# Selective scan: rows of B and C copied to all partitions by transfers instead of TensorE, deeper rings, and six of sixteen delta·u·B products on GpSimd

## The chip, the cores and the metric

The kernel runs on one core of one Trainium2 chip. The metric is the time of one execution in microseconds on the device. A profiled execution gives a trace: for each engine the start and length of its instructions, and what ended each idle stretch. The engines are PE (TensorE, the matrix unit; its weight loads are listed as PEld), DVE (VectorE), ACT (ScalarE), POOL (GpSimd) and SP (SyncE, which here only starts transfers).

## What is computed

Four blocks follow one another over a sequence of 4096 tokens of width 256: a selective state space layer (a "mixer"), an adapter, attention, and a mixture of experts. The change touches the mixer only. With 512 inner channels (d) and 16 states (n) per channel:

```python
xz = x @ W_in.T
xp, z = jnp.split(xz, 2, axis=-1)
u = silu(causal_conv4(xp) + conv_b)                # per channel
x_dbl = u @ W_x.T
dlt, Bm, Cm = jnp.split(x_dbl, [dt_rank, dt_rank + n], axis=-1)
delta = softplus(dlt @ W_dt.T + b_dt)
A = -jnp.exp(A_log)
deltaA = jnp.exp(einsum('bld,dn->bldn', delta, A))
dBu = einsum('bld,bln,bld->bldn', delta, Bm, u)
def step(state, inp):
    dA_t, dBu_t, C_t = inp
    state = dA_t * state + dBu_t
    return (state, einsum('bdn,bn->bd', state, C_t))
y = scan(step) + u * D_param
y = y * silu(z)
return y @ W_out.T
```

B and C have one value for each token and state, the same for all channels. The kernel holds channels on partitions and tokens along the free axis, so every row of B and of C (16 each, 512 tokens of float32 at a time) has to stand on all 128 partitions.

## The kernel before

**Shapes and loops.** The 4096 tokens are taken in NC = 8 chunks of TC = 512. The 512 channels are ND = 4 blocks of 128 partitions. The 16 states are NG = 4 groups of GN = 4. A chunk of the scan is therefore Q = 16 groups q = 4·d + g, each of four states. A tile of a group is 128 x 2048 float32.

**First stage, `mixer_front`** (lines 83 to 318): per chunk PE projects (L183), DVE convolves (L276, L280), ACT makes the silus, PE makes dlt, B and C in one product `p_x` (L192), and then delta follows. ACT copies `dlt` out of `p_x` (L237), PE makes `p_dt` from it (L198), and ACT goes through absolute value, relu, exponential and logarithm (L246 to L254). For B and C, `p_x` is split into three bfloat16 parts that add up to the float32 value: ACT writes the high part (L236), DVE the rest (L288), ACT the middle (L240, L242), DVE the low part (L291). The parts stay in `bc_parts` on chip. u, delta and silu(z) go to HBM. GpSimd builds at the start a matrix of ones and zeros, `sel` (L137, L142).

**Second stage, `mixer_scan`** (lines 330 to 609). For each group q, in this order:

- The product h = delta·u·B: on DVE (L537, from `p_du` in PSUM and `rep` in SBUF) for g = 0, 1, 2 and on GpSimd (L427, `product`) for g = 3, three groups ahead of its use.
- ACT makes exp(delta·A) for each of the four states into a ring of RD = 3 PSUM tiles `p_dA` (L485).
- DVE scans, four instructions (L544), in place in h, a ring of RH = 4.
- GpSimd multiplies by C into `hC`, a ring of RA = 2 (L437).
- PE adds the four states of `hC` into `p_y` with an identity (L592).
- Small steps: GpSimd makes du = delta·u once per block (L418), ACT copies it to the one PSUM tile `p_du` (L472) and keeps the last state (L477), DVE multiplies `p_y` by silu(z) (L555, `epilogue`), SP stores that and loads u, delta and silu(z) of the next chunk (`store`, `load`, L390 to L395).

**Rows of B and C.** PE spreads each row over the partitions by a product of `sel` with `bc_parts` (L580, `spread`) and ACT copies it from PSUM to `rep` (L467, `copy_reps`): 32 rows of 512 per chunk, in the last slots of one chunk (AHEAD) and the first two of the next (BEHIND).

Each engine has its own program, written out by hand; it runs in that order, and semaphores tie the engines. ACT's program is a row of slots, one for each q: four exponentials, the row copies that are due, the state of q − 1, and the copy of du at the end of a block.

Of the kernel before, what the change touches and what calls it, by code (L numbers as in the profile page):

```python
# [12 lines left out]
F32 = mybir.dt.float32  # L13
# [69 lines left out]
def mixer_front(nc, S, D, keep):  # L83
# [4 lines left out]
    bc_parts = keep["bc_parts"]  # L88
    with Mem(nc) as m:
# [10 lines left out]
        bc_rest = m.sb("s1_bc_rest", [2 * NS, TC])  # L100
        bc_mid = m.sb("s1_bc_mid", [2 * NS, TC], BF16)
# [15 lines left out]
        hi_ready, rest_ready, mid_ready, low_ready = S("hi_ready"), S("rest_ready"), S("mid_ready"), S("low_ready")  # L117
# [11 lines left out]
        ident, sel = keep["ident"], keep["sel"]  # L129
        cleared, ident_ready, sel_cleared, sel_step = S("cleared"), S("ident_ready"), S("sel_cleared"), S("sel_step")  # L130

        with nc.Block() as block:
            @block.gpsimd
            def _(pool):

                set_identity(pool, ident, cleared, ident_ready)
                pool.memset(sel[:], 0.0).then_inc(sel_cleared, 1)  # L137
                pool.wait_ge(sel_cleared, 1)
                for part in range(3):

                    pool.wait_ge(sel_step, part)
                    pool.affine_select(out=sel[:], in_=sel[:], compare_op=ALU.not_equal, fill=1.0,  # L142
                                       base=-2 * NS * part, pattern=[[-1, 2 * NS], [0, P]],
                                       channel_multiplier=1).then_inc(sel_step, 1)

            @block.sync
            def _(sp):
                prime(sp, [dlt_ready, rest_ready, xdbl_ready, dt_ready, low_ready, delta_ready, *z_out, *u_out, *delta_out])
# [7 lines left out]
                with sp.Fori(0, NC) as c:  # L156
                    for d in range(ND):
                        sp.wait_ge(z_ready, c * ND + (Z0 + d + 1))
                        sp.dma_start(D["sz"][d * P:(d + 1) * P, bass.ds(c * TC, TC)], sz[:, d, :]).then_inc(z_out[d], 16)
                        sp.wait_ge(u_ready, c * ND + (U0 + d + 1))  # L160
                        sp.dma_start(D["u"][d * P:(d + 1) * P, bass.ds(c * TC, TC)], u[:, d, :]).then_inc(u_out[d], 16)
                    for d in range(ND):
                        sp.wait_ge(delta_ready, PRIMED + c * ND + (d + 1))
                        sp.dma_start(D["delta"][d * P:(d + 1) * P, bass.ds(c * TC, TC)],
                                     delta[:, d, :]).then_inc(delta_out[d], 16)

                for d in range(ND):
# [5 lines left out]
            def _(pe):  # L173
# [38 lines left out]
            def _(act):  # L212
# [20 lines left out]
                def delta_of(c):  # L233
                    act.wait_ge(xdbl_ready, PRIMED + c + 1)
                    act.wait_ge(dt_ready, PRIMED + c * ND)
                    nc.scalar.copy(bc_parts[0:2 * NS, bass.ds(c * TC, TC)], p_x[0:2 * NS, :]).then_inc(hi_ready, 1)  # L236
                    nc.scalar.copy(dlt[:], p_x[2 * NS:2 * NS + RK, :]).then_inc(dlt_ready, 1)  # L237
                    act.wait_ge(rest_ready, PRIMED + c + 1)
                    act.wait_ge(low_ready, PRIMED + c)
                    nc.scalar.copy(bc_mid[:], bc_rest[:]).then_inc(mid_ready, 1)  # L240
                    act.wait_ge(mid_ready, c + 1)
                    nc.scalar.copy(bc_parts[2 * NS:4 * NS, bass.ds(c * TC, TC)], bc_mid[:])  # L242
# [27 lines left out]
            def _(dve):  # L270
# [59 lines left out]
def mixer_scan(nc, S, D, keep):  # L330
# [4 lines left out]
    bc_parts = keep["bc_parts"]  # L335
# [3 lines left out]
    RH, RA, RP, RD = 4, 2, 2, 3  # L339
    POOL_G = (3,)  # L340
    DVE_G = [g for g in range(NG) if g not in POOL_G]
    REP_ORDER = [("B", 0), ("B", 1), ("C", 0), ("B", 2), ("C", 1), ("B", 3), ("C", 2), ("C", 3)]
    AHEAD = {13: [0], 14: [1, 2], 15: [3, 4]}
    BEHIND = {0: [5, 6], 1: [7]}
    FIRST = {0: [3, 4], 1: [5, 6], 2: [7]}
    with Mem(nc) as m:
# [11 lines left out]
        sel = keep["sel"]  # L358
# [3 lines left out]
        p_du = m.ps("s2_p_du", [P, 1, TC])  # L362
        p_rep = [m.ps(f"s2_p_rep{i}", [P, TC]) for i in range(RP)]
# [4 lines left out]
        rep_mm, rep_ready = S("rep_mm"), S("rep_ready")  # L368
# [5 lines left out]
        SUM0, YZ0, DBU0 = RA, 2, 1  # L374
        NB = len(DVE_G)


        def dbu_count(c, d, g):
            return c * (ND * NB) + (d * NB + sum(x <= g for x in DVE_G) + DBU0)

        def reps_done(kind, g):
            return RP + (REP_ORDER.index((kind, g)) + 1) * GN

        with nc.Block() as block:
            @block.sync
            def _(sp):
# [11 lines left out]
                for d in range(ND):  # L398
# [14 lines left out]
            def _(pool):  # L413
# [6 lines left out]
                def product(c, q):  # L420
# [4 lines left out]
                    if d == 0:  # L425
                        pool.wait_ge(rep_ready, c * (2 * NS) + reps_done("B", g))
# [3 lines left out]
                def chunk(c, last):  # L430
                    for q in range(Q):
                        d, g = divmod(q, NG)
                        if d == 0:
                            pool.wait_ge(rep_ready, c * (2 * NS) + reps_done("C", g))
# [8 lines left out]
                        if (q + 3) % NG in POOL_G and q + 3 < Q:  # L443
# [9 lines left out]
            def _(act):  # L453
                def copy_reps(c, part, wait_c):

                    kind, g = REP_ORDER[part]
                    if wait_c is not None and kind == "B":
                        if g in POOL_G:
                            act.wait_ge(pool_dbu, wait_c * (ND * len(POOL_G)) + ND * len(POOL_G))
                        else:  # L460
                            act.wait_ge(dbu_ready, dbu_count(wait_c, ND - 1, g))
                    elif wait_c is not None:
                        act.wait_ge(hc_ready, wait_c * Q + (RH + Q - NG + g + 1))
                    for j in range(GN):
                        k = part * GN + j
                        act.wait_ge(rep_mm, c * (2 * NS) + (k + 1))
                        nc.scalar.copy(rep[:, "BC".index(kind), g * GN + j, :], p_rep[k % RP][:]).then_inc(rep_ready, 1)  # L467

                def copy_du(c, d):
                    act.wait_ge(du_ready, c * ND + (d + 1))  # L470
                    act.wait_ge(dbu_ready, dbu_count(c, d, -1))
                    nc.scalar.copy(p_du[:, 0, :], du[:, d, :]).then_inc(du_copied, 1)  # L472
# [6 lines left out]
                def slot(c, q, ahead, first):  # L479
# [3 lines left out]
                    for n in range(GN):  # L483
                        act.wait_ge(scanned, c * (Q * GN) + max(q * GN + n + 1, RD))
                        nc.scalar.activation(p_dA[(q * GN + n) % RD][:], delta[:, d, :], ACT.Exp,  # L485
                                             scale=A[:, d, g * GN + n:g * GN + n + 1]).then_inc(da_ready, 1)
                    if first:
                        for part in FIRST.get(q, ()):
                            copy_reps(c, part, None)
                    else:  # L490
                        for part in BEHIND.get(q, ()):
                            copy_reps(c, part, c - 1)
                    if ahead:
                        for part in AHEAD.get(q, ()):
                            copy_reps(c + 1, part, c)
# [9 lines left out]
                act.sem_inc(rep_ready, RP)  # L505
# [5 lines left out]
                for part in range(3):  # L511
                    copy_reps(0, part, None)
                copy_du(0, 0)
                for q in range(Q):
                    slot(0, q, True, True)
                with act.Fori(1, NC - 1) as c:
                    for q in range(Q):
                        slot(c, q, True, False)
                for q in range(Q):
                    slot(NC - 1, q, False, False)  # L520

            @block.vector
            def _(dve):
                def chunk(c, first):
                    for q in range(Q):
                        d, g = divmod(q, NG)
                        hb = h[q % RH]
                        if g in POOL_G:
                            dve.wait_ge(pool_dbu, c * (ND * len(POOL_G)) + (d * len(POOL_G) + POOL_G.index(g) + 1))
                        else:  # L530
                            if g == 0:
                                dve.wait_ge(du_copied, c * ND + (ND + d + 1))
                            if d == 0:
                                dve.wait_ge(rep_ready, c * (2 * NS) + reps_done("B", g))
# [37 lines left out]
            def _(pe):  # L572
                def spread(c, part):

                    kind, g = REP_ORDER[part]
                    for j in range(GN):
                        k = part * GN + j
                        row = "BC".index(kind) * NS + g * GN + j
# [17 lines left out]
                def chunk(c, last):  # L596
                    for q in range(Q):
                        add_states(c, q)
                        if not last:
                            for part in {10: [0], 11: [1, 2], 12: [3, 4], 13: [5, 6], 14: [7]}.get(q, ()):  # L600
                                spread(c + 1, part)
# [3 lines left out]
                for part in range(len(REP_ORDER)):  # L605
                    spread(0, part)
# [1497 lines left out]
def finish(nc, S, D, keep):  # L2104
# [69 lines left out]
    "sz": ((DI, L), F32), "u": ((DI, L), F32), "delta": ((DI, L), F32), "yz": ((DI, L), F32),  # L2174
# [103 lines left out]
```

## Time and profile before

| what | us |
|---|---|
| median of three runs (3661.98 to 3669.22) | 3665.67 |
| the profiled execution's own time | 3673.04 |
| its span, first to last instruction | 3671.3 |
| `mixer_front` in it | 0 to about 270 |
| `mixer_scan` in it | about 273 to 1200 |
| all that follows, not touched | about 1200 to 3671 |

Everything up to 1200 us belongs to the two stages of the change. The stages follow each other behind a barrier, so a stage that ends earlier brings all that follows forward by as much. The sums below are made against the profiled execution.

### The profile page before, as it was taken

The page shows a single profiled execution, that of the slowest core. Times are in us where ns is not written, and L with a number is a line of the kernel's source. Part 1 is how long each engine was busy: PE and PEld are TensorE (multiplying, and loading weights), DVE is VectorE, ACT ScalarE, POOL GpSimd, SP SyncE. Part 2 cuts the span into 40 slices and gives each one's busy share as a digit, 9 for nine tenths or more (in the row PEclk, how much of TensorE's full clock was granted, in tenths as well). Part 3 has the DMA queues.
Part 4 walks back from the last instruction along what each step waited for, and adds up shares of the span by engine and source line. Part 5 has one row for each costly group of instructions (what it writes and reads, how often), then busy time and mean ns, then how long its engine had stood idle before and what let it go on. Part 6 is the DMA issues. An engine that isn't in the chain of part 4 may idle for free. (4 is left out here: it accounts for less than half of the span.)

```text
span 3671.3 us, 46840 instructions
## 1 busy us (share of the span) xinstructions
PE 3077.8 (84%) x13688; PEld 1278.8 (35%) x13689; DVE 2755.7 (75%) x5005; ACT 1999.9 (54%) x4033; POOL 1095.7 (30%) x880
## 2 busy tenths in 40 slices
PE   7866777777776769899999999999999998729993
PEld 2222222232222645322333333333332322616662
DVE  6668889999999446988888988898886755523335
ACT  6765555555554114556776777777777766202221
POOL 1007778988889003310002100111000012240003
PEclk8777888888888989999999999999999999759997
DMA  3221111111110415400011000100000000641113
GB/s 128 96 109 58 34 34 34 34 46 34 34 34 20 146 45 147 115 13 7 7 33 33 11 8 20 40 13 11 13 11 3 3 4 11 237 155 32 31 34 101
DMA packets 150428, 181.83 MB, mean 50 GB/s; under 512 B 33922, under 2 KB 110980, under 8 KB 149876
## 3 DMA queue, kind: packets, MB, share of 16 engines
q1 hardware_dynamic: 143748, 157.85, 14.1%
q0 software_dynamic: 6512, 21.89, 1.7%
q8 instruction: 86, 1.41, 0.2%
q14 instruction: 82, 0.67, 0.1%
HBM read 106.16 MB, written 73.14 MB: 49 GB/s over the span
## 5 line engine op out<-in xcount | busy, mean ns | idle before, releaser
L1453 ACT ACTIVATE xt<-s_p 128x512 f32<-128x512 f32 (+3 forms) x2304 | 1115.1, 584 | 482.6 <-PE s_p L1349 480.9
L1475 DVE TENSOR_REDUCE s_mx<-s_p 128x1 f32<-128x512 f32 x1792 | 1096.2, 679 | 169.0 <-PE s_p L1338 168.7
L1338 PE MATMUL s_p<-s_ks,s_qs 96*128 96x512 bf16 (+3 forms) x2304 | 821.2, 365 | 37.6 <-DVE s_mx L1475 29.1
L1349 PE MATMUL s_p<-s_qs,s_ks 99*128 99x512 bf16 (+3 forms) x2304 | 821.0, 365 | 20.0 <-ACT xt L1453 10.6
L592 PE MATMUL s_p_y<-s_hC,ident 128*128 128x512 f32 x1024 | 553.5, 694 | 148.4 <-POOL s_hC L437 148.1
L544 DVE TENSOR_TENSOR_SCAN s_h<-s_p_dA,s_state,s_h 128x512 f32<-128x512 f32 x512 | 615.2, 1264 | 29.1 <-ACT s_p_dA L485 17.5
L437 POOL TENSOR_TENSOR s_hC<-s_h,s_rep 128x2048 f32<-128x2048 f32 x128 | 577.5, 4517 | 153.8 <-PE s_p_y L592 86.8
L1304 POOL TENSOR_SCALAR_AFFINE_SELECT xt<-xt 128x128 f32<-128x128 f32 x512 | 149.6, 292 | 1446.3 <-ACT xt L1453 1421.6
L485 ACT ACTIVATE s_p_dA<-s_delta,s_A 128x512 f32<-128x512 f32 x512 | 346.7, 690 | 358.5 <-DVE s_h L544 357.2
L1368 PE MATMUL s_p_oT<-xt,s_v 128*17 128x512 f32 (+3 forms) x4608 | 515.9, 564 | 0.0
L1338 PEld LDWEIGHTS s_p<-s_ks,s_qs 96*128 96x128 bf16 x2304 | 223.0, 97 | 526.6 <-DVE s_mx L1475 301.9
L592 PEld LDWEIGHTS s_p_y<-s_hC,ident 128*128 128x128 f32 x1024 | 221.4, 223 | 461.3 <-issue 249.2
L1349 PEld LDWEIGHTS s_p<-s_qs,s_ks 99*128 99x128 bf16 x2304 | 222.3, 97 | 343.2 <-ACT xt L1453 233.3
L1470 DVE CUSTOM_DVE_ANT_0 s_p<-s_p,s_mask 128x128 f32<-128x128 f32 (+3 forms) x512 | 235.3, 521 | 84.6 <-PE s_p L1338 84.0
L537 DVE TENSOR_TENSOR s_h<-s_p_du,s_rep 128x2048 f32<-128x2048 f32 x96 | 217.8, 2268 | 40.6 <-ACT s_state L477 26.6
L580 PE MATMUL s_p_rep<-bc_parts,sel 96*128 (+1 forms) x256 | 101.9, 434 | 117.0 <-ACT s_rep L467 94.6
L1368 PEld LDWEIGHTS s_p_oT<-xt,s_v 128*17 128x17 f32 x4608 | 106.8, 97 | 253.2 <-issue 146.3
L2044 ACT COPY expert_in<-s_p_h 128x512 f32<-128x512 f32 x39 | 22.8, 585 | 299.0 <-PE s_p_h L1993 299.0
L467 ACT COPY s_rep<-s_p_rep 128x512 f32<-128x512 f32 x256 | 136.9, 586 | 25.3 <-PE s_p_rep L580 25.1
L1993 PE MATMUL s_p_h<-w,expert_in 128*128 x312 | 149.2, 602 | 0.5 <-issue 0.5
L427 POOL TENSOR_TENSOR s_h<-s_du,s_rep 128x2048 f32<-128x2048 f32 x32 | 144.9, 4527 | 2.4 <-ACT s_rep L467 2.4
L2011 PE MATMUL s_p_y<-w,expert_in 128*128 x624 | 144.2, 383 | 1.1 <-ACT expert_in L2052 1.1
(223 smaller groups left out, 2590.7 us busy)
## 6 DMA issues: line engine op xcount, KB each, us to landing
qk<-s_ks SPq DMA_DIRECT2D x66, 128.0 KB
sz<-s_sz SPq DMA_DIRECT2D x32, 256.0 KB, 2.5
u<-s_u SPq DMA_DIRECT2D x32, 256.0 KB, 2.8
delta<-s_delta SPq DMA_DIRECT2D x32, 256.0 KB, 2.0
s_delta<-delta SPq DMA_DIRECT2D x32, 256.0 KB, 3.5
s_u<-u SPq DMA_DIRECT2D x32, 256.0 KB, 4.0
s_sz<-sz SPq DMA_DIRECT2D x32, 256.0 KB, 4.3
yz<-s_yz SPq DMA_DIRECT2D x32, 256.0 KB, 2.3
```

The costliest lines, as they stand in the source:

```text
L437: pool.tensor_tensor(hC[q % RA][:], h[q % RH][:], rep[:, 1, g * GN:(g + 1) * GN, :], ALU.mult).then_inc(hc_ready, 1)
L485: nc.scalar.activation(p_dA[(q * GN + n) % RD][:], delta[:, d, :], ACT.Exp, scale=A[:, d, g * GN + n:g * GN + n + 1]).then_inc(da_ready, 1)
L537: nc.vector.tensor_tensor(hb[:], p_du[:].to_broadcast([P, GN, TC]), rep[:, 0, g * GN:(g + 1) * GN, :], ALU.mult).then_inc(dbu_ready, 1)
L544: nc.vector.tensor_tensor_scan(hb[:, n, :], p_dA[k % RD][:], hb[:, n, :], state[:, d, at:at + 1], ALU.mult, ALU.add).then_inc(scanned, 1)
L592: mm = nc.tensor.matmul(p_y[d % 2][:], ident[:], hC[q % RA][:, n, :], start=False, stop=g == NG - 1 and n == GN - 1)
L1304: pool.affine_select(out=pt[j % RPQ][:, hh, x * P:(x + 1) * P], in_=pt[j % RPQ][:, hh, x * P:(x + 1) * P], compare_op=ALU.is_ge, fill=0.0, ...
L1338: mm = nc.tensor.matmul(p[:, 0:w], qs[0:SR, q_slot(ph), hh * TC + i * P:hh * TC + (i + 1) * P], ks[0:SR, k_slot(G, kc), hh * TC:hh * TC + ...
L1349: nc.tensor.matmul(p_2[k % R2B][:, off:TC], ks[0:SR + 3, k_slot(G, g), hh * TC + x * P:hh * TC + (x + 1) * P], qs[0:SR + 3, q_slot(ph), hh ...
L1368: mm = nc.tensor.matmul(p_oT[hh * 32:hh * 32 + VC, off:TC], v[:, 4 * g + x, G * GH + hh, :], pt[j % RPQ][:, hh, off:TC], start=g == 0 and ...
L1453: nc.scalar.activation(pt[j % RPQ][:, hh, off:TC], p_2[k % R2B][:, off:TC], ACT.Exp, scale=DH ** -0.5).then_inc(exp_ready, 1)
L1470: nc.vector.tensor_tensor_reduce(out=p_1[n % R1B][:, 0:w], in0=p_1[n % R1B][:, 0:w], in1=mask1[:, TC - w:TC], scale=1.0, scalar=NEG, op0=A ...
L1475: nc.vector.reduce_max(mx[:, ph % 2, hh * 4 + i, kc:kc + 1], p_1[n % R1B][:, 0:w], AXX).then_inc(s1_taken, 1)
```

## The change

- `mixer_front`: the split into three parts is gone, and `sel` with it. ACT copies dlt first, then B and C as float32 into `bc`, and SP stores that to a new HBM tensor of 32 x 4096.
- `mixer_scan`: `spread` and `copy_reps` are gone. `load_rep` starts one transfer for each group of four rows of B or C, which reads them from HBM for all 128 partitions (a source step of 0) into `rep`, 1 MB each, eight per chunk. SP starts those of chunk 0, between the loads of its first and its second block. ACT starts those of the later chunks, in the slots where it copied rows.
- Rings: `hC` from 2 to 4 tiles, `p_dA` from 3 to 4, `p_du` from 1 to 2. The PSUM comes from the two `p_rep` tiles.
- The product is GpSimd's for q = 3, 5, 7, 11, 13, 15 and DVE's for the other ten.

The core of the diff:

```diff
-    RH, RA, RP, RD = 4, 2, 2, 3
-    POOL_G = (3,)
...
-    AHEAD = {13: [0], 14: [1, 2], 15: [3, 4]}
-    BEHIND = {0: [5, 6], 1: [7]}
...
+    RH, RA, RD, RU = 4, 4, 4, 2
+    POOL_Q = (3, 5, 7, 11, 13, 15)
+    DVE_Q = [q for q in range(Q) if q not in POOL_Q]
+    REP_ORDER = [("B", 0), ("B", 1), ("B", 3), ("C", 0), ("B", 2), ("C", 1), ("C", 2), ("C", 3)]
+    AHEAD = {13: [("B", 0)], 14: [("B", 1), ("C", 0)], 15: [("B", 2), ("B", 3), ("C", 1)]}
+    BEHIND = {0: [("C", 2)], 1: [("C", 3)]}
...
+        def load_rep(eng, c, kind, g):
+            rows = "BC".index(kind) * NS + g * GN
+            eng.dma_start(rep[:, "BC".index(kind), g * GN:(g + 1) * GN, :],
+                          D["bc"][rows:rows + GN, bass.ds(c * TC, TC)].unsqueeze(0).to_broadcast([P, GN, TC])
+                          ).then_inc(rep_in[kind, g], 16)
...
-                for d in range(ND):
+                load(0, 0)
+                for kind, g in REP_ORDER:
+                    load_rep(sp, 0, kind, g)
+                for d in range(1, ND):
                     load(0, d)
...
-                        if (q + 3) % NG in POOL_G and q + 3 < Q:
+                        if q + 3 in POOL_Q:
                             product(c, q + 3)
...
-                    for j in range(GN):
-                        k = part * GN + j
-                        act.wait_ge(rep_mm, c * (2 * NS) + (k + 1))
-                        nc.scalar.copy(rep[:, "BC".index(kind), g * GN + j, :], p_rep[k % RP][:]).then_inc(rep_ready, 1)
+                def next_rep(c, kind, g):
+
+                    if kind == "B":
+                        if pool_count(0, Q - NG + g):
+                            act.wait_ge(pool_dbu, pool_count(c - 1, Q - NG + g))
+                        act.wait_ge(dbu_ready, dbu_count(c - 1, ND - 1, g))
+                    else:
+                        act.wait_ge(hc_ready, (c - 1) * Q + (RH + Q - NG + g + 1))
+                    load_rep(act, c, kind, g)
...
-                        if g in POOL_G:
-                            dve.wait_ge(pool_dbu, c * (ND * len(POOL_G)) + (d * len(POOL_G) + POOL_G.index(g) + 1))
+                        if q in POOL_Q:
+                            dve.wait_ge(pool_dbu, pool_count(c, q))
...
-                        pe.wait_ge(rep_ready, c * (2 * NS) + (k + 1))
-                        nc.tensor.matmul(p_rep[k % RP][:], sel[:, row, :], bc_parts[:, bass.ds(c * TC, TC)],
-                                         start=True, stop=True).then_inc(rep_mm, 1)
```

GpSimd in the scan, the last chunk's groups 0 to 8, before. `s_hC` is the product with C, `s_h` the product with B, `s_du` is delta·u:

```order
L437 TENSOR_TENSOR s_hC<-s_h,s_rep 128x2048
L427 TENSOR_TENSOR s_h<-s_du,s_rep 128x2048
L437 TENSOR_TENSOR s_hC<-s_h,s_rep 128x2048
L418 TENSOR_TENSOR s_du<-s_delta,s_u 128x512
L437 TENSOR_TENSOR s_hC<-s_h,s_rep 128x2048 x3
L427 TENSOR_TENSOR s_h<-s_du,s_rep 128x2048
L437 TENSOR_TENSOR s_hC<-s_h,s_rep 128x2048
L418 TENSOR_TENSOR s_du<-s_delta,s_u 128x512
L437 TENSOR_TENSOR s_hC<-s_h,s_rep 128x2048 x3
```

The same stretch now:

```order
L426 TENSOR_TENSOR s_hC<-s_h,s_rep 128x2048
L416 TENSOR_TENSOR s_h<-s_du,s_rep 128x2048
L426 TENSOR_TENSOR s_hC<-s_h,s_rep 128x2048
L407 TENSOR_TENSOR s_du<-s_delta,s_u 128x512
L426 TENSOR_TENSOR s_hC<-s_h,s_rep 128x2048
L416 TENSOR_TENSOR s_h<-s_du,s_rep 128x2048
L426 TENSOR_TENSOR s_hC<-s_h,s_rep 128x2048 x2
L416 TENSOR_TENSOR s_h<-s_du,s_rep 128x2048
L426 TENSOR_TENSOR s_hC<-s_h,s_rep 128x2048
L407 TENSOR_TENSOR s_du<-s_delta,s_u 128x512
L426 TENSOR_TENSOR s_hC<-s_h,s_rep 128x2048 x3
```

Each half of a chunk has three products on GpSimd instead of two; the one that stood for q = 7 behind group 4 has company behind group 2, for q = 5.

ACT at the end of chunk 0, slots 13 to 15, before:

```order
L485 ACTIVATE s_p_dA<-s_delta,s_A 128x512 x4
L467 COPY s_rep<-s_p_rep 128x512 x4
L477 COPY s_state<-s_h 128x4
L485 ACTIVATE s_p_dA<-s_delta,s_A 128x512 x4
L467 COPY s_rep<-s_p_rep 128x512 x8
L477 COPY s_state<-s_h 128x4
L485 ACTIVATE s_p_dA<-s_delta,s_A 128x512 x4
L467 COPY s_rep<-s_p_rep 128x512 x8
L477 COPY s_state<-s_h 128x4
L472 COPY s_p_du<-s_du 128x512
```

And now, the same slots:

```order
L469 ACTIVATE s_p_dA<-s_delta,s_A 128x512 x4
L357 DMA s_rep<-bc 128x4x512
L461 COPY s_state<-s_h 128x4
L469 ACTIVATE s_p_dA<-s_delta,s_A 128x512 x4
L357 DMA s_rep<-bc 128x4x512 x2
L461 COPY s_state<-s_h 128x4
L469 ACTIVATE s_p_dA<-s_delta,s_A 128x512 x4
L357 DMA s_rep<-bc 128x4x512 x3
L461 COPY s_state<-s_h 128x4
L456 COPY s_p_du<-s_du 128x512
```

Four copies, eight and eight have become one transfer start, two and three, at the same places between the exponentials and the copy of the state.

## Rows read from the trace of the kernel before

**Rows 1.** Busy time by stretch, scan chunk (busy us, PE's granted clock, DMA share, GB/s)

```profile
core 0: us, PE busy (x) PEld busy (x) DVE busy (x) ACT busy (x) POOL busy (x), PEclk, DMA share, GB/s
864.00:980.00 116.00, 86.99 (x177) 33.98 (x178) 108.60 (x83) 66.36 (x122) 95.43 (x25) 0.85 0.12 36
```

**Rows 2.** DVE timeline at a chunk's end (start, length, engine, line, idle before)

```profile
721.00 4.81 DVE L544 TENSOR_TENSOR_SCAN s_h<-s_p_dA,s_state,s_h 128x512 f32<-128x512 f32 x4
725.73 2.27 DVE L537 TENSOR_TENSOR s_h<-s_p_du,s_rep 128x2048 f32<-128x2048 f32 x1
728.12 4.81 DVE L544 TENSOR_TENSOR_SCAN s_h<-s_p_dA,s_state,s_h 128x512 f32<-128x512 f32 x4
732.84 0.67 DVE L555 TENSOR_TENSOR s_yz<-s_p_y,s_sz 128x512 f32<-128x512 f32 x1
735.38 4.81 DVE L544 TENSOR_TENSOR_SCAN s_h<-s_p_dA,s_state,s_h 128x512 f32<-128x512 f32 x4 [1.87 <-ACT s_p_dA L485]
743.77 2.29 DVE L537 TENSOR_TENSOR s_h<-s_p_du,s_rep 128x2048 f32<-128x2048 f32 x1 [3.59 <-ACT s_state L477]
...
765.72 4.80 DVE L544 TENSOR_TENSOR_SCAN s_h<-s_p_dA,s_state,s_h 128x512 f32<-128x512 f32 x4
770.88 2.29 DVE L537 TENSOR_TENSOR s_h<-s_p_du,s_rep 128x2048 f32<-128x2048 f32 x1 [0.36 <-ACT s_p_du L472]
...
856.43 2.29 DVE L537 TENSOR_TENSOR s_h<-s_p_du,s_rep 128x2048 f32<-128x2048 f32 x1 [3.59 <-ACT s_state L477]
```

**Rows 3.** GpSimd timeline, a stretch in which it does not wait

```profile
647.11 4.51 POOL L427 TENSOR_TENSOR s_h<-s_du,s_rep 128x2048 f32<-128x2048 f32 x1
651.58 4.51 POOL L437 TENSOR_TENSOR s_hC<-s_h,s_rep 128x2048 f32<-128x2048 f32 x1
656.04 1.28 POOL L418 TENSOR_TENSOR s_du<-s_delta,s_u 128x512 f32<-128x512 f32 x1
657.27 13.49 POOL L437 TENSOR_TENSOR s_hC<-s_h,s_rep 128x2048 f32<-128x2048 f32 x3
670.70 4.54 POOL L427 TENSOR_TENSOR s_h<-s_du,s_rep 128x2048 f32<-128x2048 f32 x1
```

**Rows 4.** Waits in the scan: who waited for whom (us, times, longest)

```profile
POOL s_hC L437 <- PE s_p_y L592: 86.8, 39, 7.6
POOL s_hC L437 <- DVE s_h L544: 66.9, 26, 12.2
```

**Rows 5.** One line's durations, min/median/max ns: DVE's product

```profile
L537 DVE TENSOR_TENSOR s_h<-s_p_du,s_rep x96: 2260/2265/2292, 285.5 to 1176.4; 128x2048 f32<-128x2048 f32 x96
```

**Rows 6.** First stage's timeline, one chunk's start of delta

```profile
132.50 0.57 ACT L236 CAST bc_parts<-s_p_x 32x512 f32 x1 [3.14 <-PE s_p_x L192]
133.10 0.58 ACT L237 COPY s_dlt<-s_p_x 16x512 f32<-16x512 f32 x1
...
133.73 2.87 PE L198 MATMUL s_p_dt<-s_dlt,s_w_dt 16*128 16x512 f32 x4 [1.43 <-ACT s_dlt L237]
...
135.98 0.62 ACT L240 CAST s_bc_mid<-s_bc_rest 32x512 bf16<-32x512 f32 x1 [2.31 <-DVE s_bc_rest L288]
...
137.35 0.69 ACT L246 ACTIVATE s_absv<-s_p_dt,s_vecs 128x512 f32<-128x512 f32 x1
...
143.76 16.25 PE L183 MATMUL s_p_proj<-s_xT,s_w_in 128*128 x32
...
163.78 0.57 ACT L236 CAST bc_parts<-s_p_x 32x512 f32 x1 [3.14 <-PE s_p_x L192]
```

**Rows 7.** DMA issues over the span (KB each, median us to landing)

```profile
s_yz<-yz SPq DMA_DIRECT2D x8, 1024.0 KB, 5.6
...
w<-in_w SPq DMA_DIRECT2D x8, 1024.0 KB, 12.1
```

**Rows 8.** Stretches with several large loads at once (granted clock, DMA share, GB/s)

```profile
1206.00:1208.00 2.00, 0.50 1.06 371
1208.00:1210.00 2.00, 0.50 1.06 380
```

**Rows 9.** Timelines at the scan's two ends

```profile
279.32 1.26 POOL L418 TENSOR_TENSOR s_du<-s_delta,s_u 128x512 f32<-128x512 f32 x1 [262.40 <-DMA s_sz<-sz]
...
285.53 2.29 DVE L537 TENSOR_TENSOR s_h<-s_p_du,s_rep 128x2048 f32<-128x2048 f32 x1 [8.79 <-ACT s_p_du L472]
...
1197.28 0.69 DVE L555 TENSOR_TENSOR s_yz<-s_p_y,s_sz 128x512 f32<-128x512 f32 x1 [8.37 <-PE s_p_y L592]
```

**Rows 10.** PE timeline in the scan: one group of eight matmul records, two groups

```profile
666.33 3.70 PE L592 MATMUL s_p_y<-s_hC,ident 128*128 128x512 f32 x8 [0.77 <-POOL s_hC L437]
...
679.75 9.40 PE L592 MATMUL s_p_y<-s_hC,ident 128*128 128x512 f32 x16 [5.24 <-POOL s_hC L437]
```

**Rows 11.** SP's transfer starts, two of 1 MB and one that waited longest

```profile
1201.37 0.50 SPq L703 DMA_DIRECT2D s_yz<-yz  x1
...
1203.14 1.29 SPq L705 DMA_DIRECT2D s_xin<-in_x  x1
```

More of the change, by code:

```diff
@@ L136, in _ @@
                 set_identity(pool, ident, cleared, ident_ready)
[L137 to L144, printed above, removed]
             @block.sync
             def _(sp):
-                prime(sp, [dlt_ready, rest_ready, xdbl_ready, dt_ready, low_ready, delta_ready, *z_out, *u_out, *delta_out])
+                prime(sp, [dlt_ready, bc_ready, bc_out, xdbl_ready, dt_ready, delta_ready, *z_out, *u_out, *delta_out])
                 x_from = D["xT"].rearrange("(k p) n -> p k n", p=P)
@@ L235, in delta_of @@
                     act.wait_ge(dt_ready, PRIMED + c * ND)
[L236 removed]
                     nc.scalar.copy(dlt[:], p_x[2 * NS:2 * NS + RK, :]).then_inc(dlt_ready, 1)
[L238 to L242, printed above, removed]
+                    act.wait_ge(bc_out, PRIMED + c * 16)
+                    nc.scalar.copy(bc[:], p_x[0:2 * NS, :]).then_inc(bc_ready, 1)
                     act.wait_ge(delta_ready, PRIMED + c * ND)
@@ L361, in mixer_scan @@
         p_dA = [m.ps(f"s2_p_dA{i}", [P, TC]) for i in range(RD)]
-        p_du = m.ps("s2_p_du", [P, 1, TC])
-        p_rep = [m.ps(f"s2_p_rep{i}", [P, TC]) for i in range(RP)]
+        p_du = [m.ps(f"s2_p_du{i}", [P, 1, TC]) for i in range(RU)]
         p_y = [m.ps(f"s2_p_y{i}", [P, TC]) for i in range(2)]
@@ L367, in mixer_scan @@
         chunk_in = [S(f"chunk_in{d}") for d in range(ND)]
-        rep_mm, rep_ready = S("rep_mm"), S("rep_ready")
+        rep_in = {(kind, g): S(f"rep_in{kind}{g}") for kind in "BC" for g in range(NG)}
         da_ready, du_ready, du_copied = S("da_ready"), S("du_ready"), S("du_copied")
@@ L477, in keep_state, with slot @@
                     nc.scalar.copy(state[:, d, g * GN:(g + 1) * GN], h[q % RH][:, :, TC - 1]).then_inc(state_ready, 1)
-                def slot(c, q, ahead, first):
+                def slot(c, q, ahead, behind):
                     d, g = divmod(q, NG)
@@ L483, in slot @@
                     for n in range(GN):
-                        act.wait_ge(scanned, c * (Q * GN) + max(q * GN + n + 1, RD))
+                        act.wait_ge(scanned, c * (Q * GN) + (q * GN + n + 1))
                         nc.scalar.activation(p_dA[(q * GN + n) % RD][:], delta[:, d, :], ACT.Exp,
                                              scale=A[:, d, g * GN + n:g * GN + n + 1]).then_inc(da_ready, 1)
[L487 to L492, printed above, removed]
+                    if behind:
+                        for kind, g_of in BEHIND.get(q, ()):
+                            next_rep(c, kind, g_of)
                     if ahead:
-                        for part in AHEAD.get(q, ()):
-                            copy_reps(c + 1, part, c)
+                        for kind, g_of in AHEAD.get(q, ()):
+                            next_rep(c + 1, kind, g_of)
                     if q:
@@ L510, in _ @@
                 act.wait_ge(a_ready, 1)
-                for part in range(3):
-                    copy_reps(0, part, None)
                 copy_du(0, 0)
                 for q in range(Q):
-                    slot(0, q, True, True)
+                    slot(0, q, True, False)
                 with act.Fori(1, NC - 1) as c:
                     for q in range(Q):
-                        slot(c, q, True, False)
+                        slot(c, q, True, True)
                 for q in range(Q):
-                    slot(NC - 1, q, False, False)
+                    slot(NC - 1, q, False, True)
             @block.vector
```

78 lines of the change are left out of this document (24 added, 54 removed).

## The prediction, made before the changed kernel was run

> **What bounds the kernel now.** I began with busy time by stretch. In a scan chunk [rows 1] VectorE works 108.6 of 116 us, GpSimd 95.4, PE 87.0 and ACT 66.4, so the scan belongs to VectorE. Its timeline gives the real cost of a step, from start to start [rows 2]: four scans take 4.72 us (728.12 to 732.84), a product 2.39 (725.73 to 728.12) and an epilogue 0.6. A chunk has 16 × 4.72 + 12 × 2.39 + 4 × 0.6 = 106.6 us of work. Three waits are added at a chunk's end and in its first block: 1.87 us for ACT's exponentials, 3.59 for ACT's copy of the state, 0.36 for the copy of du. The sum, 112.4, is the period that the rows show (743.77 to 856.43, 112.7). So ACT, busy with row copies in slots 13 to 1, takes 5.8 us of each chunk from VectorE. The list of waits [rows 4] says that GpSimd idles 86.8 us for PE and 66.9 us for VectorE in the scan. That costs nothing while VectorE is the bound, and would cost if GpSimd became it.
>
> The second place is the first stage [rows 6]. From one B/C copy to the next a chunk takes 31.3 us (132.50 to 163.78). PE ends `p_x`, ACT copies the high part and then dlt (133.10), PE makes `p_dt`, but ACT reaches the first absolute value at 137.35 only, because the middle part waits 2.31 us for VectorE's rest. Behind it stands the chain to the last `p_dt`, PE's projections (143.76, 16.25 us) and the next `p_x`.
>
> **First stage.** dlt is copied first, at 132.5 to 133.1. PE starts `p_dt` at once; the first of its two products is half of the four records, 1.4 of 2.87 us [rows 6], so it is there at 134.6, and the float32 copy of B and C lies beside it. The absolute value moves from 137.35 to 134.6: 2.75 us. Since the chain behind it runs on ACT and PE without another entry, the chunk shortens by as much: 8 × 2.75 = **22 us**. The new store of 64 KB is one more start on SP's queue ahead of delta's stores, which waits for a copy that is over 10 us older than delta; it costs nothing. The construction of `sel` stood beside the first loads and gives nothing.
>
> **Scan, the work of the two engines.** Two products leave VectorE: 106.6 − 2 × 2.39 = 101.8 us per chunk. GpSimd's steps from start to start are 4.48 us for a large one and 1.23 for du [rows 3]. It has 16 + 6 large ones and four du: 22 × 4.48 + 4 × 1.23 = 103.5 us. So **GpSimd becomes the bound, by 1.7 us**, if nothing makes it wait. Where could it? I count from the end of its product for q = 7.
>
> - Start of block 2. GpSimd does hC5 and du (5.7 us), ACT copies du (0.6), VectorE makes product 8 from 6.4 on and ends its scans at 6.4 + 2.4 + 4.7 = 13.5. GpSimd gets to hC8 after hC6 and hC7, at 14.7. VectorE waits 1.7 us, GpSimd not, with 1.2 us to spare.
> - End of the chunk. The du of the next chunk follows twelve large steps and two du, at 57.4. ACT copies it by 58.0, and group 0 is scanned at 65.1. GpSimd has hC14 and hC15 in between and comes at 66.4. Again 1.2 us to spare.
> - The new waits stand on ACT: a transfer for C1 waits in slot 15 for hC13 (56.2), with the state and the copy of du queued behind it, but that du ends only at 57.4. C2 waits in slot 0 for hC14 (61.9); the exponentials of group 1 behind it are wanted at 67.5. Both fit.
> - PE needs 3.7 us a group, and 4.7 when it had idled 5.2 us before [rows 10]; GpSimd makes one every 6.5 on average and never faster than 4.48. With four `hC` tiles and no spreading in between, the 86.8 us of [rows 4] should go.
> - ACT loses 32 row copies and gains eight transfer starts. SP's starts take 0.5 to 1.29 us [rows 11]; eight of those, 4 to 10 us, fit where 17 us of copies were.
>
> **Scan, the transfers.** No row shows a transfer that reads one place for all partitions, so its price is bounded. Several ordinary loads together move 371 to 380 GB/s [rows 8], 2.8 us per MB. The slowest 1 MB load on SP's queue lands after 12.1 us, ordinary ones after 5.6 with their fixed part [rows 7]. I take 2.8, since those are also pieces of 1 or 2 KB from HBM to all partitions. What the kernel can bear follows from the times above: B1 may start at 45, C3 is wanted by hC3 at 90 (66.4, then hC0, product 3, hC1, du, hC2, product 5). In these 44.5 us seven groups and two of SP's block loads and stores, 9 MB, must land: **4.9 us per MB** is the limit, and each further us per MB costs 9 us a chunk.
>
> **Scan, the sum.** On the time axis of before, the first du is ready as now [rows 9]. C0 is the fourth transfer, 279.3 + 4 × 2.8 = 290.5; hC0, product 3, hC1 to 304.0. Block 1's load stands behind all eight: 279.3 + 8 × 2.8 + 2.1 = 303.8, no wait. du, hC2, product 5, hC3, hC4 and product 7 end at 327.6. Then 7 × 103.5, then 65.2 to the last hC, then 3.7 for PE: 1121.0, where the last epilogue now starts at 1197.3 [rows 9]. That is 76 us less. The two margins of 1.2 us are thin; between no overrun and the 5.8 us per chunk that VectorE loses today I take 1.5, nearer to the calculated zero, 12 us in all. So the scan gives **64 us**. The profiled execution took 3673.0 us: 3673.0 − 22 − 64 = 3587. It lay 7.4 us above the median of the runs, so in runs **3580 us**.
>
> **The rivals.**
>
> *The hand-over eats more.* If C1's wait in ACT's slot 15 comes one GpSimd step (4.5 us) late, group 0 is scanned at 69.6 and GpSimd waits 3.2 us in each of seven chunks, and as much again at the start of block 2: 7 × 6.4 = 45 in place of my 12, 3613 us. For it: this is where the waits stand today [rows 2]. Against it: ACT's work there shrinks.
>
> *The rows land at half the rate,* 5.6 us per MB. Then each chunk waits 9 × 0.7 = 6.3 us (44 in seven), and the start is later by 8 × 2.8 = 22: 64 + 12 − 66 = 10 us are left of the scan's gain (here without the 12, as the wait covers the hand-over), 3673 − 22 − 10 − 7 = 3634. Against it speak [rows 8]; for it, that all partitions read the same four rows of 2 KB. The Trainium skill (DMA: Bandwidth & Descriptors, Latency and other measured facts) has copies whose partitions' streams lie a large power of two apart at 103 instead of 207 GB/s; here the streams lie on the same bytes, and no row shows which way that falls.
>
> *Slower than before: the rows come at a third of the rate,* 8.4 us per MB. The 16 DMA engines all read the same few KB, and if these reads are served one after another, GpSimd stands at C1 to C3 of every chunk: 9 × 3.5 = 31 us per chunk, 220 in seven, and 45 at the start: 3673 − 22 − 76 + 265 − 7 = 3833. It decides from about 6 us per MB on, where waits and start eat 76 + 22 us. The 12.1 us row [rows 7] says that a 1 MB load can be that late, though I see no sign that the reading was at fault there.
>
> *GpSimd and VectorE block each other.* Then 16 more GpSimd products would hold VectorE for 16 × 4.48 = 72 us, and nothing but the first stage is left, 3652. The rows say no: all 96 products of VectorE take 2260 to 2292 ns [rows 5], though GpSimd works most of that time. The Trainium skill (Perfetto Trace Analysis, Optimizing Scalar/DVE Operations) warns that the two share an SBUF read port, so that moving work from one to the other might not help. By that rule the sum would be 3652; the trace disagrees for this product, whose du comes from PSUM.
>
> *No change:* PE falls behind. From 7.0 us a group (112.7 / 16) the scan would be as long as before. The longest group shown is 4.7 [rows 10].
>
> **How the numbers follow.** Forecast 0.55, hand-over 0.15, half rate 0.10, a third or worse 0.13, blocking 0.02, PE or another loss that cancels the gain 0.05. The range takes in the first three, 0.80: below, the margins hold (12 us), the first stage gives 3.1 us a chunk (3 more in all) and the runs' spread of 7 is added, so 3555 with a little left; above, half rate with a few us of hand-over, 3645. A measurement of this kernel tells 0.2% (7 us) from no change. Faster by more: the first three and part of blocking, 0.81; within: 0.06; slower: 0.13.
>
> **What would show it.** In the changed kernel's trace: the first stage some 22 us shorter, with the absolute value 2 us or so behind the copy of dlt; GpSimd nearly without idle in the scan, 176 large steps, its idle for PE gone; VectorE waiting for the copy of du at groups 0 and 8; a period of 103.5 to 105; `rep` transfers of 1 MB landing within 6 us. I am wrong if a transfer of rows ends GpSimd's or VectorE's waits, if the period is above 108, or if the products' lengths change.

## The result, and the profile after

| what | before | after |
|---|---|---|
| median of five runs each, us | 3665.67 (3661.98 to 3669.87) | 3679.35 (3678.28 to 3684.83) |
| ratio of after to before | | 1.0038 [1.0024, 1.0052] |
| the profiled execution's own time | 3673.04 | 3679.35 |
| first du of the scan | 279.32 | 251.01 |
| last epilogue of the scan | 1197.28 | 1203.84 |

The change makes the kernel slower by 0.4%. The forecast was 3580 us, 2.3% faster than before. The scan starts 28.3 us earlier and ends 6.6 us later, so it has become 35 us longer where 64 less were forecast. What follows the scan is as it was.

The costliest groups of GpSimd and of VectorE's product, and the DMA issues (median us to landing), of the page after:

```profile
L426 POOL TENSOR_TENSOR s_hC<-s_h,s_rep 128x2048 f32<-128x2048 f32 x128 | 576.1, 4521 | 47.2 <-DMA s_rep<-bc 45.6
...
L515 DVE TENSOR_TENSOR s_h<-s_p_du,s_rep 128x2048 f32<-128x2048 f32 x80 | 182.0, 2275 | 82.2 <-ACT s_p_du L456 51.2
L416 POOL TENSOR_TENSOR s_h<-s_du,s_rep 128x2048 f32<-128x2048 f32 x48 | 217.2, 4524 | 62.2 <-DMA s_rep<-bc 62.2
...
s_rep<-bc ACTq DMA_DIRECT2D x56, 1024.0 KB, 24.0
...
s_delta<-delta SPq DMA_DIRECT2D x32, 256.0 KB, 12.7
```

A 1 MB transfer of rows takes 24.0 us from its start to landing, with those ahead of it in the queue, where the forecast wanted 6, and a transfer of rows ends both of GpSimd's waits. The products themselves are as long as ever: 4.52 us on GpSimd, 2.27 on VectorE.

GpSimd's waits from 240 to 1200 us, after (us, times, longest):

```profile
...
POOL s_h L416 <- DMA s_rep<-bc: 62.2, 7, 9.7
POOL s_hC L426 <- DMA s_rep<-bc: 45.6, 15, 21.7
POOL s_hC L426 <- DVE s_h L522: 1.6, 1, 1.6
```

The waits for PE and for VectorE of [rows 4], 86.8 and 66.9 us, are gone as forecast. 107.8 us of waiting for rows stand in their place. GpSimd's timeline shows where, at the scan's start and in the second chunk (start, length, engine, line, idle before):

```profile
251.01 1.26 POOL L407 TENSOR_TENSOR s_du<-s_delta,s_u 128x512 f32<-128x512 f32 x1 [249.45 <-DMA s_sz<-sz]
273.99 4.49 POOL L426 TENSOR_TENSOR s_hC<-s_h,s_rep 128x2048 f32<-128x2048 f32 x1 [21.72 <-DMA s_rep<-bc]
...
286.33 4.50 POOL L426 TENSOR_TENSOR s_hC<-s_h,s_rep 128x2048 f32<-128x2048 f32 x1 [3.38 <-DMA s_rep<-bc]
303.43 1.26 POOL L407 TENSOR_TENSOR s_du<-s_delta,s_u 128x512 f32<-128x512 f32 x1 [12.60 <-DMA s_sz<-sz]
...
322.53 4.53 POOL L416 TENSOR_TENSOR s_h<-s_du,s_rep 128x2048 f32<-128x2048 f32 x1
327.02 4.50 POOL L426 TENSOR_TENSOR s_hC<-s_h,s_rep 128x2048 f32<-128x2048 f32 x1
...
383.13 1.26 POOL L407 TENSOR_TENSOR s_du<-s_delta,s_u 128x512 f32<-128x512 f32 x1
384.35 13.47 POOL L426 TENSOR_TENSOR s_hC<-s_h,s_rep 128x2048 f32<-128x2048 f32 x3
407.36 4.49 POOL L416 TENSOR_TENSOR s_h<-s_du,s_rep 128x2048 f32<-128x2048 f32 x1 [9.54 <-DMA s_rep<-bc]
412.43 4.49 POOL L426 TENSOR_TENSOR s_hC<-s_h,s_rep 128x2048 f32<-128x2048 f32 x1 [0.57 <-DMA s_rep<-bc]
416.88 1.26 POOL L407 TENSOR_TENSOR s_du<-s_delta,s_u 128x512 f32<-128x512 f32 x1
419.01 4.52 POOL L426 TENSOR_TENSOR s_hC<-s_h,s_rep 128x2048 f32<-128x2048 f32 x1 [0.87 <-DMA s_rep<-bc]
...
1134.97 4.52 POOL L426 TENSOR_TENSOR s_hC<-s_h,s_rep 128x2048 f32<-128x2048 f32 x1
```

The row of 384.35, three products in 13.47 us without a wait, is hC14, hC15 and the next chunk's hC0: the hand-over from one chunk to the next, the place with 1.2 us to spare, held. Behind it product 3 waits 9.54 us for B's last rows, and the two hC products of the second and third state groups a little more, in every chunk. From the end of product 7 in the first chunk to that in the last (327.02 to 1134.97) seven periods take 807.95 us, **115.4 us each** instead of 103.5.

The rate in three stretches in which almost nothing but rows moves, after (stretch, length, granted clock, DMA share, GB/s):

```profile
254.00:258.00 4.00, 0.50 0.99 168
258.00:262.00 4.00, 0.50 1.01 176
262.00:266.00 4.00, 0.50 0.99 168
```

The DMA engines are busy all the time and move 171 GB/s, against 371 to 380 in [rows 8]. A transfer of four rows to all partitions, 1 MB in the prediction's count, writes 1.05 million bytes, so it costs 6.1 us.

### The profile page after: what moved, and what is told of

It is laid out like the page before. It is cut to its first block and busy times, and to the rows that moved or that the text cites. A ratio compares the mean times of both kernels' runs of the same rounds, so it can differ in the third digit from the quotient of the medians.

```text
span 3677.3 us, 45762 instructions
## 1 busy us (share of the span) xinstructions
PE 2986.0 (81%) x13432; PEld 1251.6 (34%) x13433; DVE 2709.6 (74%) x4973; ACT 1860.8 (51%) x3761; POOL 1149.5 (31%) x892
## 5 line engine op out<-in xcount | busy, mean ns | idle before, releaser
L560 PE MATMUL s_p_y<-s_hC,ident 128*128 128x512 f32 x1024 | 567.1, 707 | 361.0 <-POOL s_hC L426 360.7
L515 DVE TENSOR_TENSOR s_h<-s_p_du,s_rep 128x2048 f32<-128x2048 f32 x80 | 182.0, 2275 | 82.2 <-ACT s_p_du L456 51.2
L416 POOL TENSOR_TENSOR s_h<-s_du,s_rep 128x2048 f32<-128x2048 f32 x48 | 217.2, 4524 | 62.2 <-DMA s_rep<-bc 62.2
L2095 POOL DMA_INDIRECT s_f<-sorted_out,slot x32 | 31.6, 988 | 347.3 <-PEq L2077 337.8
L176 PE MATMUL s_p_proj<-s_xT,s_w_in 128*128 (+1 forms) x256 | 125.4, 653 | 9.3 <-DMA s_w_dt<-in_w_dt 9.3
```

Of the source, the lines that this page charges most:

```text
L416: pool.tensor_tensor(h[q % RH][:], du[:, d:d + 1, :].to_broadcast([P, GN, TC]), rep[:, 0, g * GN:(g + 1) * GN, :], ALU.mult).then_inc(pool ...
L515: nc.vector.tensor_tensor(hb[:], p_du[d % RU][:].to_broadcast([P, GN, TC]), rep[:, 0, g * GN:(g + 1) * GN, :], ALU.mult).then_inc(dbu_read ...
L560: mm = nc.tensor.matmul(p_y[d % 2][:], ident[:], hC[q % RA][:, n, :], start=False, stop=g == NG - 1 and n == GN - 1)
```

## The experiments

Edits are relative to the changed kernel, and ratios are to the kernel before on the same chip. Two explanations of the slow rows stood at the start: either the engines are slowed by reading the **same place** for every partition, or by **how the four rows of a group lie**, 16 KB apart in `bc` (4096 tokens of float32). The rival outside the transfers was that six products are too many for GpSimd.

**Own rows for every partition.**

```diff
-                          D["bc"][rows:rows + GN, bass.ds(c * TC, TC)].unsqueeze(0).to_broadcast([P, GN, TC])
+                          D["u" if kind == "B" else "delta"].rearrange("(p r) n -> p r n", p=P)[:, :, bass.ds(c * TC, TC)]
```

> Each row transfer keeps its size, its pieces of 2 KB, its queue and its place, but every partition reads four rows of its own (of u in place of B, of delta in place of C), so that no two partitions read one place; B and C are thereby left out of the computation. Theory A (128 partitions reading the same 8 KB is what halves the rate): the transfers move 350 GB/s or more, 3 us per MB, GpSimd's waits for rows go, the period falls from 115.4 to 104 to 106 us, the start shortens by some 25 us: about 3585 us. Rival B (the rate is that of the shape, of the destination or of the traffic beside it): 170 to 180 GB/s as now, 3675 to 3685 us.

Measured: 3566.28 us, ratio 0.972 [0.9702, 0.9737]. Its three stretches:

```profile
254.00:258.00 4.00, 0.50 1.05 393
258.00:262.00 4.00, 0.50 1.05 387
262.00:266.00 4.00, 0.50 1.05 386
```

So it is what the transfers read that costs the time: bytes written, number of transfers, rings, waits and the split of the products are all as in the changed kernel. The 16 KB between the four rows cannot be the cause alone, for it is kept: `u` and `delta` have rows of 16 KB too, and each partition reads four that follow one another. What is gone is that all partitions read the same rows. Two possibilities are left: reading one place slows by itself, or only together with how the shared rows lie.

**One piece of 8 KB per group.** `bc` is laid out by chunk, so that a group's four rows of 512 stand behind one another. All partitions still read the same place.

```diff
-    "bc": ((2 * NS, L), F32),
+    "bc": ((NC, 2 * NS, TC), F32),
...
-                    sp.dma_start(D["bc"][:, bass.ds(c * TC, TC)], bc[:]).then_inc(bc_out, 16)
+                    sp.dma_start(D["bc"][bass.ds(c, 1), :, :].rearrange("a r n -> (a r) n"), bc[:]).then_inc(bc_out, 16)
...
-            eng.dma_start(rep[:, "BC".index(kind), g * GN:(g + 1) * GN, :],
-                          D["bc"][rows:rows + GN, bass.ds(c * TC, TC)].unsqueeze(0).to_broadcast([P, GN, TC])
+            eng.dma_start(rep[:, "BC".index(kind), g * GN:(g + 1) * GN, :].rearrange("p r n -> p (r n)"),
+                          D["bc"][bass.ds(c, 1), rows:rows + GN, :].rearrange("a r n -> a (r n)").to_broadcast([P, GN * TC])
```

> The rows of B and C lie chunk by chunk in HBM, so that the four rows of a group are one piece of 8 KB for each partition instead of four of 2 KB. Theory A (same place): the partitions still read one place, 160 to 190 GB/s, 3670 to 3690 us. Rival (the pieces of 2 KB cost it): above 300 GB/s, 3 to 3.5 us per MB, 3585 to 3600 us.

Measured: **3563.47 us, ratio 0.9711 [0.9693, 0.973]**, the fastest kernel of the study, with nothing left out. The same three stretches, and GpSimd's timeline, of this kernel:

```profile
254.00:258.00 4.00, 0.50 1.01 428
258.00:262.00 4.00, 0.50 1.01 426
262.00:266.00 4.00, 0.50 1.01 422
```

```profile
260.91 4.51 POOL L426 TENSOR_TENSOR s_hC<-s_h,s_rep 128x2048 f32<-128x2048 f32 x1 [9.25 <-DMA s_rep<-bc]
...
297.90 4.51 POOL L426 TENSOR_TENSOR s_hC<-s_h,s_rep 128x2048 f32<-128x2048 f32 x1
...
377.61 1.29 POOL L407 TENSOR_TENSOR s_du<-s_delta,s_u 128x512 f32<-128x512 f32 x1
378.83 4.53 POOL L426 TENSOR_TENSOR s_hC<-s_h,s_rep 128x2048 f32<-128x2048 f32 x1
383.31 4.53 POOL L416 TENSOR_TENSOR s_h<-s_du,s_rep 128x2048 f32<-128x2048 f32 x1
...
401.21 4.52 POOL L426 TENSOR_TENSOR s_hC<-s_h,s_rep 128x2048 f32<-128x2048 f32 x1
```

425 GB/s from one place of 8 KB for all partitions: sharing a place is not enough to slow the transfer; how the shared bytes lie counts too. GpSimd waits for rows once, at the start, and from then on runs through: 297.90 to 401.21 is a period of 103.3 us, and the last epilogue starts at 1089.8.

**Rows 20 KB apart instead of 16.**

```diff
-    "bc": ((2 * NS, L), F32),
+    "bc": ((2 * NS, L + 1024), F32),
```

> The HBM tensor of B and C gets rows of 20 KB instead of 16 KB, nothing else. If the four rows of a group fall on one part of HBM because they lie a power of two apart, and this is what halves the rate: some 300 GB/s, about 3600 us. Theory A in its plain form (all partitions on the same row at a time, wherever the next row lies): 170 GB/s, 3675 to 3685 us.

Measured: 3568.51 us, ratio 0.9726 [0.9707, 0.9745], at 324 to 333 GB/s. Four pieces of 2 KB are somewhat slower than one of 8 KB, but they are not what halves the rate: one number in the layout gives all but 5 us of the gain.

**Four products on GpSimd, the rows slow as in the changed kernel.**

```diff
-    POOL_Q = (3, 5, 7, 11, 13, 15)
+    POOL_Q = (3, 7, 11, 15)
```

> The transfers and the rings stay, GpSimd makes the product for four groups again (3, 7, 11, 15). Theory A says that the late rows set the period: GpSimd has 9 us less work per chunk with which to make up for waiting on rows; VectorE has 4.8 us more. I expect a period of 108 to 111 us instead of 115.4, so 3635 to 3655 us. If instead the six products were the gain that the late rows hide, it is slower than the changed kernel: 3690 or more.

Measured: 3664.35 us, ratio 0.9986 [0.9974, 0.9997]: a smaller gain than expected. GpSimd's wait of product 3 for rows stays, 62.8 us against 62.2, and the period is 113.4 us. So the sixteen products that GpSimd is spared are not what made the changed kernel slow; while the rows are late they cost 15 us by the times and 19 by the ratios, and a later run shows what they bring when the rows are in time.

**One row of 2 KB for all four** (three of four rows are left out).

```diff
-                          D["bc"][rows:rows + GN, bass.ds(c * TC, TC)].unsqueeze(0).to_broadcast([P, GN, TC])
+                          D["bc"][rows:rows + 1, bass.ds(c * TC, TC)].unsqueeze(0).to_broadcast([P, GN, TC])
```

> The changed kernel, but all four rows of a group are read from the first of them, so that one transfer of 1 MB reads one single place of 2 KB 512 times; the other three rows of each group are left out of the computation. Theory T (what counts is how many different places in a 16 KB span the 128 partitions read: four rows exactly 16 KB apart count as one): the rate stays at 170 to 180 GB/s, 3670 to 3690 us. Rival (the stride of 16 KB itself costs it, because the requests of one partition hit the same part one after another; without stride there is no cost): above 300 GB/s, 3560 to 3580 us. If one place is worse than four 16 KB apart: below 100 GB/s, above 3850 us.

Measured: 3684.61 us (one run, before 3666.24). Its three stretches:

```profile
254.00:258.00 4.00, 0.50 0.93 164
258.00:262.00 4.00, 0.50 0.76 170
262.00:266.00 4.00, 0.50 0.81 169
```

Four rows 16 KB apart move as slowly as one 2 KB row read four times over: by this measure the four rows behave like one place. No distance between rows is needed for the low rate, only that all partitions read one place as small as this.

**Rows 16.5 KB apart.**

```diff
-    "bc": ((2 * NS, L), F32),
+    "bc": ((2 * NS, L + 128), F32),
```

> Rows of B and C 16 KB + 512 B apart. Theory T: the four pieces cover 3.5 KB of the 16 KB span instead of 2 KB, so 170 x 3.5 / 2 = 300 GB/s, the waits for rows nearly go, 3565 to 3585 us. Rival (only a shift by a whole piece or more helps): 170 to 200 GB/s, 3650 to 3680 us.

Measured: 3572.0 us (one run, before 3666.24), at 363 to 384 GB/s in the same three stretches. From 250 to 278 us it moves between 260 and 384, with a mean of 332, the same as with rows 20 KB apart and near the 300 that were expected. A shift of 512 bytes is enough for the time.

**Four products, with one piece per group.** Both edits from above together.

> The version with one piece of 8 KB per partition, with four products on GpSimd (3, 7, 11, 15) instead of six. Theory: with the rows in time the work of the two engines sets the period, and VectorE has 12 products again: 106.6 us of work, 106.6 to 109 with its waits for du, against 103.3 with six; eight chunks, 3590 to 3610 us. Rival (the six products give nothing, the gain is all from the rows and the rings): 3560 to 3570 us.

Measured: 3590.38 us, ratio 0.9781 [0.9761, 0.9801]. GpSimd's waits of this kernel:

```profile
POOL s_hC L426 <- DVE s_h L522: 90.8, 59, 2.7
...
POOL s_hC L426 <- DMA s_rep<-bc: 9.3, 1, 9.3
```

VectorE is the bound again and GpSimd waits for it 90.8 us in all; its products follow each other from block to block at 1009.28, 1035.86 and 1062.49, 26.6 us, so 106.4 us a chunk, close to the 106.6 of work that the prediction had added up for twelve products. Moving two more to GpSimd is worth 27 us once the rows are in time.

**The ring of `hC` at two tiles, with one piece per group.**

```diff
-    RH, RA, RD, RU = 4, 4, 4, 2
+    RH, RA, RD, RU = 4, 2, 4, 2
```

> The version with one piece of 8 KB, with the hC ring back at two tiles. Theory: PE needs 3.7 to 5.4 us for a group after an idle stretch, GpSimd comes back for a tile after 4.48 where two hC follow each other, so it waits up to 0.9 us some five times per chunk: 1 to 4 us per chunk, 3570 to 3595 us. Rival (PE without its spreading products is always in time, the ring is not needed): 3560 to 3567 us.

Measured: 3569.32 us, ratio 0.9728 [0.9709, 0.9747], just below what was expected. The interval overlaps that of four tiles. GpSimd waits 3.2 us for PE in three places; so the 86.8 us of [rows 4] go without the deeper ring. That PE no longer makes 32 spreading products per chunk is the likeliest cause, but no run puts these back by themselves, nor the rings of `p_dA` and `p_du`.

**Rows 64 KB and 1 MB apart.** Own rows had been fast with partitions 64 KB apart, so two larger distances were tried. The edit is that for 64 KB; for 1 MB the number is 262144.

```diff
-    "bc": ((2 * NS, L), F32),
+    "bc": ((2 * NS, 16384), F32),
```

> The rows of B and C are kept, at a distance of 64 KB from one another in place of 16 KB, with nothing left out. The run with own rows read fast at steps of 64 KB between partitions, over many places; this one has four rows in a group only. If what counts is that few rows stand at a distance that is a multiple of 16 KB (theory: shift below 16 KB), the rows still move at 160 to 180 GB/s and the time is 3670 to 3690 us. If higher address bits spread the rows too (rival), they move at 300 GB/s or more and the time is 3560 to 3580 us.

> The same with rows 1 MB apart, nothing left out. Theory (only a shift below 16 KB helps four rows): 160 to 180 GB/s and 3670 to 3690 us. Rival (higher address bits spread them, 64 KB or 1 MB being as good as 4 KB): 300 GB/s or more and 3560 to 3580 us. If 64 KB and 1 MB differ, the bits between them decide.

Measured (one run each, before 3675.64): 3598.14 us with 64 KB and 3568.15 us with 1 MB. The three stretches with 64 KB:

```profile
254.00:258.00 4.00, 0.50 0.78 175
258.00:262.00 4.00, 0.50 0.81 197
262.00:266.00 4.00, 0.50 0.71 228
```

And with 1 MB:

```profile
254.00:258.00 4.00, 0.50 1.05 391
258.00:262.00 4.00, 0.50 1.05 387
262.00:266.00 4.00, 0.50 1.05 386
```

At 1 MB the rival held, at 64 KB neither did: the rate starts as low as at 16 KB, is 353 GB/s from 270 to 274 us and 184 in the next 4, and the period is 105.9 us. So a shift that is no multiple of 16 KB (4 KB and 512 bytes were tried) helps but is not necessary, and whether a distance is good is not told by its being a power of two. Which bits of an address decide was not settled.

## Why the prediction was wrong, point by point

**The step that failed is the price of a row transfer.** The prediction took 2.8 us per MB, "since those are also pieces of 1 or 2 KB from HBM to all partitions". It measured 6.1. The likeness with [rows 8] was in the size of the pieces; what decided was that all partitions read the same few rows, and where these lie. Sharing is needed for the low rate (own rows at the same 16 KB came at 386 to 393 GB/s), and it is not enough (the shared rows in one piece came at 425). Why some layouts of shared rows are slow and others not stays open. With shared rows that lie otherwise (one piece, 20 KB, 16.5 KB, 1 MB apart) the same kernel moves them at 2.5 to 3.2 us per MB in the three stretches and runs in 3563 to 3572 us, inside the range and a little below the forecast; 64 KB apart, in 3598.

What hangs on this price came out close to the prediction's own rules with the right price put in. "4.9 us per MB is the limit, and each further us per MB costs 9 us a chunk": 9 × (6.1 − 4.9) = 10.8, measured 115.4 − 103.5 = 11.9. The start, later by 8 × (6.1 − 2.8) = 26.4: from the first du to the end of product 7 the forecast has 48.3 us, and the trace 327.02 − 251.01 = 76.0, 27.7 more. "It decides from about 6 us per MB on": at 6.1 the change is slower, by 0.4%. The whole sum of the profiled execution, from 3587:

| term | forecast | measured | difference, us |
|---|---|---|---|
| first du | 257.3 | 251.0 | −6 |
| first du to end of product 7 | 48.3 | 76.0 | +28 |
| seven periods | 724.5 | 808.0 | +83 |
| end of the last product 7 to the last epilogue | 68.9 | 68.9 | 0 |
| allowance for the hand-over | 12 | 0 | −12 |

3587 − 6 + 28 + 83 − 12 = 3680; measured 3679.35. With one piece the same terms are −7, −1, −1 and −12: 3566, and its profiled execution took 3566.42.

**Half rate** had the mechanism and, in the same four rows for all partitions, half of the reason, but at 5.6 us per MB; from there to 6.1 its rule adds 9 × 0.5 × 7 = 32 us for the chunks and 4 at the start, which brings 3634 to 3670. Of the 9 us that are left, 8 are the measured 11.9 against 10.8, in seven chunks. **A third of the rate** had the sign and the point from which it decides; its price was too high, and its reason (the same few KB for all, served one after another) does not hold as a rule: the same 8 KB in one piece came at 425 GB/s. I gave the two together 0.23.

Of such layouts the Trainium skill (DMA: Bandwidth & Descriptors, Latency and other measured facts) says that copies between HBM tensors fall to 103 GB/s where the partitions' rows lie 4 MB apart, and that 4 KB of padding brings the full rate back, 192 bytes not. The runs agree on the padding: 4 KB brings back 324 to 333 GB/s of the 422 to 428. They differ on the distance: here four shared rows 16 KB apart already halve the rate, where the page has 207 GB/s at 512 KB, and rows 1 MB apart do not. The page's distance lies between the rows of different partitions, here it lies between rows that all partitions read. For this pattern the measurement decides.

**First stage.** Forecast 22 us, measured 28.3 at the first du. The period of a chunk falls from 31.3 to 27.3 us. ACT's side is close to the forecast: the absolute value starts 1.8 us behind the start of the copy of dlt.

```profile
146.43 0.58 ACT L229 COPY s_dlt<-s_p_x 16x512 f32<-16x512 f32 x1 [3.05 <-PE s_p_x L185]
147.03 0.57 ACT L231 COPY s_bc<-s_p_x 32x512 f32<-32x512 f32 x1
147.06 1.98 PE L191 MATMUL s_p_dt<-s_dlt,s_w_dt 16*128 16x512 f32 x4 [0.74 <-ACT s_dlt L229]
...
148.22 0.69 ACT L235 ACTIVATE s_absv<-s_p_dt,s_vecs 128x512 f32<-128x512 f32 x1 [0.61 <-PE s_p_dt L191]
...
173.77 0.58 ACT L229 COPY s_dlt<-s_p_x 16x512 f32<-16x512 f32 x1 [3.05 <-PE s_p_x L185]
```

That gives 4.85 − 1.79 = 3.06 us per chunk instead of 2.75. The other 0.88 is mostly PE's: its projections took 16.19 us at a granted clock of 0.86 (143.76 to 159.95 before) and take 15.43 at 0.90 (127.26 to 142.69 after), which the prediction did not have. The last delta is 30.9 us earlier; of this the first du loses 2.6: the load it waits for lands 7.0 us after its start instead of 4.1, with the row transfers now right behind it.

**GpSimd as the bound, the hand-overs, PE.** Right in size, as the kernel with one piece shows: 103.3 us a period for the forecast 103.5, and GpSimd busy for all of it. The two margins of 1.2 us held in the changed kernel too, so the hand-over rival and the 12 us set aside for it were not needed. **The transfer starts** were a miss of the same origin. ACT's eight, for which the prediction had 4 to 10 us, take 14.1 us at the first hand-over, and the longest of the scan 6.7; SP's eight take 29.2, with one of 10.7, and block 1's loads stand behind them (the 12.60 us at 303.43). With one piece SP's take 5.1 us and none of ACT's more than 0.39.

**GpSimd and VectorE do not block each other:** VectorE's 80 products take 2262 to 2292 ns after, 2260 to 2292 before [rows 5], with 48 products on GpSimd instead of 32. The Trainium skill (Perfetto Trace Analysis, Optimizing Scalar/DVE Operations) warns of a shared SBUF read port; for this product, with one operand in PSUM, both traces disagree. The rival's 3652 leaves the offset of 7 us between the profiled execution and the runs out; by the prediction's own terms it is 3673 − 22 − 7 = 3644.

## What to carry to other kernels

Price a transfer by the addresses it reads at once, not only by its bytes and the size of its pieces: write down whether all partitions read the same few rows and the distance between these, and where no row shows such a pattern, measure it or lay the rows behind one another before you rely on a rate. Work out, as here, the price at which a transfer stops being hidden; when the price that you take and that limit are less than a factor of two apart, and the pattern stands in no row, the limit deserves more of the chance than the sum behind it. A change that looks lost may be one number from its gain: with the rows in one piece the same change is 2.9% faster than before.

## What was not expected of the hardware

- The rate of rows read from HBM for all 128 partitions hangs on their layout: one piece of 8 KB 422 to 428 GB/s; four rows of 2 KB at 16.5 KB 363 to 384 (260 to 384 over a longer stretch), at 20 KB 324 to 333, at 1 MB 386 to 391, at 64 KB between 175 and 353, at 16 KB 168 to 176; one row of 2 KB read four times 164 to 170. The median landing of ACT's transfers in the later chunks gives much the same order: one piece 5.4 us, 1 MB 5.6, 20 KB 7.0, 16.5 KB 10.4, 64 KB 17.5, one row 23.9, 16 KB 24.0.
- A distance of 16 KB between four rows is slow only where all partitions read the same rows; with own rows for each partition, at the same 16 KB, the rate is 386 to 393.
- The DMA share does not tell these apart: it reads 0.99 at 168 GB/s and 1.01 at 428. A full share with few GB/s is the sign to look for.
- Reading one place of 8 KB for all partitions (422 to 428) is no slower than reading own rows for each (386 to 393). That it is faster may lie in its one piece of 8 KB instead of four of 2 KB; no run tells the two apart.
